# Eight-core four-layer transformer: the first layer's feed-forward branch moved, in float32r halves, into that layer's attention block

**Profiler page.** How to read it: one execution, slowest core, us unless ns; L and a number is a source line. 1 busy time by engine, 2 the same in 40 slices (tenths; PEclk the granted TensorE clock), 3 DMA queues, 4 the chain that set the end, 5 groups by cost and what they waited for, 6 DMA issues and landing times. The chain is left out here.

```text
span 989.0 us, 18865 instructions; the slowest of 8 cores (970.0 to 989.0 us)
## 1 busy us (share of the span) xinstructions
PE 841.2 (85%) x7077; PEld 484.0 (49%) x7077; DVE 624.7 (63%) x1096; ACT 573.1 (58%) x1131; POOL 153.1 (15%) x342
## 2 busy tenths in 40 slices
PE   3499999999897458999999999999839545999957
PEld 2033333333444225566556666666526523777745
DVE  3678888885101648568578787785145662888844
ACT  3067777778532344678688888877514333555522
POOL 0100000000000040001010110010000005878500
PEclk9589999999998668589799999999969966999959
DMA  3214445431000245858867886974000023221100
GB/s 74 79 52 120 117 142 159 139 108 32 1 1 0 98 155 169 235 182 253 232 210 234 270 251 210 268 215 141 1 0 2 0 77 82 59 64 54 41 1 6
DMA packets 117087, 112.09 MB, mean 113 GB/s; under 512 B 20596, under 2 KB 104612, under 8 KB 116996
## 3 DMA queue, kind: packets, MB, share of 16 engines
q1 hardware_dynamic: 112884, 109.63, 37.4%
q10 hardware_dynamic: 4112, 1.25, 0.6%
HBM read 64.71 MB, written 45.91 MB: 112 GB/s over the span
## 5 line engine op out<-in xcount | busy, mean ns | idle before, releaser
L1434 DVE TENSOR_REDUCE l_att_negmax<-psum 128x1 f32<-128x1024 f32 x128 | 155.8, 1224 | 44.6 <-PE psum L1355 44.6
L1481 ACT ACTIVATE l_att_probsT<-psum 128x512 f32<-128x512 f32 x256 | 149.0, 598 | 46.6 <-PE psum L1374 44.8
L1036 DVE TENSOR_REDUCE l_att_negmax<-psum 128x1 f32<-128x1024 f32 x128 | 156.8, 1225 | 4.4
L1108 ACT ACTIVATE l_att_probsT<-psum 128x512 f32<-128x512 f32 x156 | 93.3, 602 | 21.7 <-PE psum L896 18.0
L1034 DVE TENSOR_TENSOR psum<-psum,l_att_bias 128x256 f32<-128x256 f32 (+1 forms) x128 | 52.3, 409 | 82.7 <-PE psum L875 82.4
L1374 PE MATMUL psum<-l_att_qb,l_att_kb 75*128 75x512 bf16 x256 | 97.5, 384 | 0.6 <-ACT l_att_probsT L1481 0.3
L1355 PE MATMUL psum<-l_att_ka,l_att_qa 72*128 72x512 bf16 x256 | 83.2, 409 | 14.8 <-DMA l_att_ka<-l_k_dram 12.6
L1388 PE MATMUL psum<-l_att_probsT,l_att_v 128*32 128x256 f32 x1024 | 81.6, 391 | 0.4 <-issue 0.2
L891 PE MATMUL psum<-ident,l_att_windows 128*128 128x128 f32 x352 | 70.2, 290 | 4.9 <-DMA l_att_q<-l_att_max_rows 3.4
L1120 ACT ACTIVATE l_att_windows<-psum,l_att_negmax 128x256 f32<-128x256 f32 (+1 forms) x128 | 59.2, 463 | 12.5 <-DVE l_att_negmax L1036 12.5
L561 ACT ACTIVATE l_att_probs<-psum,l_att_negmax 128x1024 f32<-128x1024 f32 x32 | 35.7, 1117 | 50.3 <-DVE l_att_negmax L509 50.3
(11 more groups left out here) (380 smaller groups left out, 1544.4 us busy)
## 6 DMA issues: line engine op xcount, KB each, us to landing
l_bias_scratch<-l_att_bias_rows SPq DMA_DIRECT2D x16, 1024.0 KB, 9.3
l_att_bias<-l_bias_scratch SPq DMA_DIRECT2D x16, 1024.0 KB, 9.7
l_band_scratch<-l_att_windows SPq DMA_DIRECT2D x32, 512.0 KB, 5.6
l_att_band<-l_band_scratch SPq DMA_DIRECT2D x16, 1024.0 KB, 7.4
l_bias_scratch<-l_fill SPq DMA_DIRECT2D x8, 384.0 KB
l_band_scratch<-l_fill SPq DMA_DIRECT2D x8, 384.0 KB
l_att_qa<-l_q_dram SPq DMA_DIRECT2D x16, 144.0 KB
l_att_ka<-l_k_dram SPq DMA_DIRECT2D x16, 144.0 KB
```

Of the source, the lines that this page charges most:

```text
L1036: nc.vector.tensor_reduce(negmax[head % 2][:, u:u + 1], flat, AX.X, ALU.max, negate=True).then_inc(maxed, 1)
L1108: nc.scalar.activation(probsT[n % NP][:, half * CH:(half + 1) * CH], turned_bank[half], ACT.Exp).then_inc(probs_ready[half], 1)
L1434: nc.vector.tensor_reduce(negmax[j][:, u:u + 1], score_bank[s % 2].rearrange("p a n -> p (a n)"), AX.X, ALU.max, negate=True).then_inc(max ...
L1481: nc.scalar.activation(probsT[s % NP][:, h * CH:(h + 1) * CH], turned_bank[h], ACT.Exp).then_inc(probs_ready[h], 1)
```

**Timings so far.**

| | before |
|---|---|
| median of 3 runs | 988.53 us (987.79 to 1013.32) |
| profiled execution | 990.83 us, span of its slowest core 989.0 us |
| spans of the 8 cores | 970.0 to 989.0 us, clock 0.898 to 0.916 |
| PE busy | 841.2 us (85%) |
| DVE busy | 624.7 us (63%) |
| ACT busy | 573.1 us (58%) |
| POOL busy | 153.1 us (15%) |

**Reference program.**

```python
x = L0_attn_input_sequence            # 2 x 1024 x 128, float32
xn = _layernorm(x, axis=-1)
s = _L0_attn_ref(xn, L0_attn_w_qkv, L0_attn_w_out)     # 16 heads of 8, softmax over 1024 keys
g = _silu(_L0_ffn_ref(xn, k0, k1, k2, s0, s1, s2))
x = x + s * g

def _L0_ffn_ref(x, k0, k1, k2, s0, s1, s2):            # k*: boolean, 512, 512 and 128 outputs
    def _conn_dense(kernel_bool, x):
        w = jnp.where(kernel_bool, jnp.float32(1.0), jnp.float32(-1.0))
        return x @ w
    h = jnp.concatenate([x, -x], axis=-1)
    h = s0 * _conn_dense(k0, h)
    h = jax.nn.relu(h) * 2
    h = s1 * _conn_dense(k1, h)
    h = jax.nn.relu(h) * 2
    h = s2 * _conn_dense(k2, h)
    return h
```

**Change tried.**

- The feed-forward branch of the first layer leaves its own block. Its three weight matrices, its input and its hidden values become float32r; each activation is held as a high half (rounded to float32r by ScalarE) and a low half (full value less the high half, by GpSimd), and each product is made of two matmuls into the same bank. The last product is made the other way round (features by tokens).
- The first product (16 matmuls) stands ahead of pair 0 of the attention block. The second (64) is spread over the 16 steps of pair 0, four matmuls a step. The third (16) follows pair 0. The nine warm-up matmuls ahead of pair 1 go.
- ScalarE keeps each bank of the first two products twice (full and high), and converts two weight matrices in the norm block, where VectorE did that in the projection block. VectorE makes the attention block's constants, where GpSimd did.
- A small exponential on ScalarE stands at the head of the first layer's attention block, and in the second layer's ahead of its first step, so that its table is loaded there.
- The output projection, the gate, the residual and the turning and joining of later weights become one block.

```diff
-def norm_phase(c, tag, src, out, outT, gain=None, shift=None, src_loaded=None):
+def norm_phase(c, tag, src, out, outT, gain=None, shift=None, src_loaded=None, convert=None):
...
             nc.scalar.activation(rstd[:, :], rstd[:, :], ACT.Sqrt).then_inc(root, 1)
+            if convert is not None:
+                convert(act)
...
+            nc.scalar.activation(table[:, :], c.ident[:, 0:1], ACT.Exp).then_inc(exp_table, 1)
             for n in STEPS:
...
+class EarlyFfn:
...
+        self.up_bank = [c.psum[:, n, :] for n in (4, 5, 6, 7, 2, 3, 6, 7)]
+        self.mid_bank = [c.psum[:, 4 + n % 2, :] for n in range(self.CHUNKS)]
+        self.down_bank = [c.psum[:, 6 + g, :] for g in range(NC)]
+
+    def weight_steps(self, act):
+        act.wait_ge(self.loaded, self.loaded_count)
+        act.wait_ge(self.minus_made, 1)
+        for dst, src in ((self.w1, "l0_k1"), (self.w2, "l0_k2")):
+            self.nc.scalar.activation(dst[:, :, :], self.w[src][:, :, :].bitcast(U8), ACT.Identity, scale=2.0, bias=self.minus[:, 0:1])\
+                .then_inc(self.w12_made, 1)
...
+    def expand(self, pe, n):
+        g, m = divmod(n, self.FK)
+        if n == 0:
+            pe.wait_ge(self.w0_made, 1)
+            pe.wait_ge(self.x_high_made, 1)
+        if n >= 6:
+            pe.wait_ge(self.up_kept, n - 3)
+        weight, cols = self.w0[:, m * P:(m + 1) * P], slice(g * CH, (g + 1) * CH)
+        self.nc.tensor.matmul(self.up_bank[n], weight, self.x_high[:, cols], start=True, stop=False)
+        if n == 0:
+            pe.wait_ge(self.x_low_made, 1)
+        self.nc.tensor.matmul(self.up_bank[n], weight, self.x_low[:, cols], start=False, stop=True).then_inc(self.up, 1)
+
+    def mix(self, pe, n, low):
+        g, m = divmod(n, self.FK)
+        if low == 0:
+            if n == 0:
+                pe.wait_ge(self.w12_made, 2)
+            if m == 0:
+                pe.wait_ge(self.up_kept, self.FK * (g + 1))
+            after(pe, self.mid_kept, n - 1)
+        elif m == 0:
+            pe.wait_ge(self.up_low, self.FK * (g + 1))
+        for k in range(self.FK):
+            last = self.nc.tensor.matmul(self.mid_bank[n], self.w1[:, k, m * P:(m + 1) * P], self.h0[g][:, low, k, :],
+                                         start=(low == 0 and k == 0), stop=(low == 1 and k == self.FK - 1))
+        if low:
+            last.then_inc(self.mid, 1)
+
+    def contract(self, pe, g):
+        pe.wait_ge(self.mid_kept, self.FK * (g + 1))
+        for low in range(2):
+            if low:
+                pe.wait_ge(self.mid_low, self.FK * (g + 1))
+            for k in range(self.FK):
+                last = self.nc.tensor.matmul(self.down_bank[g], self.w2[:, k, :], self.h1[g][:, low, k, :],
+                                             start=(low == 0 and k == 0), stop=(low == 1 and k == self.FK - 1))
+        last.then_inc(self.down, 1)
+
+    def keep_up(self, act, n):
+        g, m = divmod(n, self.FK)
+        if n == 0:
+            act.wait_ge(self.scales_made, 2)
+        act.wait_ge(self.up, n + 1)
+        after(act, self.up_low, n - 1)
+        self.nc.scalar.activation(self.full[n % 2][:, :], self.up_bank[n], ACT.Relu, scale=self.scale[:, 0:1])
+        self.nc.scalar.activation(self.h0[g][:, 0, m, :], self.up_bank[n], ACT.Relu, scale=self.scale[:, 0:1]).then_inc(self.up_kept, 1)
...
+    def rest_up(self, pool, n):
+        g, m = divmod(n, self.FK)
+        pool.wait_ge(self.up_kept, n + 1)
+        self.nc.gpsimd.tensor_tensor(self.h0[g][:, 1, m, :], self.full[n % 2][:, :], self.h0[g][:, 0, m, :].bitcast(F32), ALU.subtract)\
+            .then_inc(self.up_low, 1)
...
-def attention_twice_phase(c, tag, q_dram, k_dram, vh, heads_out, late):
+def attention_twice_phase(c, tag, q_dram, k_dram, vh, heads_out, late, ffn):
...
             def pair(i):
-                if i == 1:
-                    warm_up(c, out_bank, 9)
                 for s in range(TILES):
...
                     if real(n, ALL):
+                        if n == 1:
+                            pe.wait_ge(ffn.up_kept, 6)
                         scores(i, s)
+                    if i == 0:
+                        ffn.mix(pe, s // 2, s % 2)
...
+                if i == 0:
+                    pe.wait_ge(max_kept, 1)
+                    for g in range(NC):
+                        ffn.contract(pe, g)
+
+            for n in range(ffn.CHUNKS):
+                ffn.expand(pe, n)
             every_pair(pe, pair)
...
+                    if i == 0 and s % 2:
+                        ffn.keep_mid(act, s // 2)
+                if i == 0:
+                    for g in range(NC):
+                        ffn.keep_down(act, g)
+
+            nc.scalar.activation(table[:, :], c.ident[:, 0:1], ACT.Exp).then_inc(exp_table, 1)
+            for n in range(ffn.CHUNKS):
+                ffn.keep_up(act, n)
             every_pair(act, pair)
...
+def gate_phase(c, w, wT, turned_weights, heads_out, late, ffn):
...
+            for g in range(NC):
+                for j in range(4):
+                    last = nc.tensor.transpose(c.psum[:, g, j * P:(j + 1) * P], heads_out[:, 4 * g + j, :], c.ident[:, :])
+                last.then_inc(turned, 1)
+            late.wait_steps(pe)
+            for n in range(SLOTS):
+                turn_weight(n)
+            pe.wait_ge(ffn.down_kept, NC)
+            for g in range(NC):
+                for j in range(4):
+                    t = 4 * g + j
+                    last = nc.tensor.transpose(c.psum[:, 2 + g, j * P:(j + 1) * P], ffn.downT[:, t * P:(t + 1) * P], c.ident[:, :])
+                last.then_inc(gate_turned, 1)
+            for g in range(NC):
+                pe.wait_ge(kept, g + 1)
+                for j in range(4):
+                    t = 4 * g + j
+                    last = nc.tensor.matmul(c.psum[:, 4 + g, j * P:(j + 1) * P], headsT[:, t * P:(t + 1) * P], w["l0_out"][:, :],
+                                            start=True, stop=True)
+                last.then_inc(mixed, 1)
+            for n in range(SLOTS, len(turned_weights)):
+                turn_weight(n)
+            pe.wait_ge(weight_kept, len(turned_weights))
...
+            for n in range(SLOTS):
+                dve.wait_ge(weight_turned, (n // 4 + 1) * 4)
+                nc.vector.tensor_copy(turned_weights[n][0], turned_slot(n)).then_inc(weight_kept, 1)
+            for q, scale in ((w["l1_fc1_q"][:, :], w["l1_fc1_s"][:, :]), (w["l1_fc2_q"][:, :, :], w["l1_fc2_s"][:, :, :])):
+                nc.vector.scalar_tensor_tensor(scale, q, -128.0, scale, ALU.add, ALU.mult).then_inc(scaled, 1)
+            nc.vector.tensor_scalar(w["l1_fc2_b"][:, :], w["l1_fc2_b"][:, :], 0.5, None, ALU.mult).then_inc(scaled, 1)
```

More of the change, by code:

```diff
@@ L9 @@
 F32 = mybir.dt.float32
+F32R = mybir.dt.float32r
 BF16 = mybir.dt.bfloat16
@@ L80, in recycle_phase, with load_phase @@
     c.sems.clear()
-def load_phase(c, x_dram, loads, x_loaded, loaded):
+def load_phase(c, x_dram, loads, x_loaded, loaded, minus, minus_made):
     nc = c.nc
@@ L103, in _ @@
             nc.gpsimd.memset(c.ident[:, :], 0.0).then_inc(zeroed, 1)
+            nc.gpsimd.memset(minus[:, :], -1.0).then_inc(minus_made, 1)
             pool.wait_ge(zeroed, 1)
@@ L649, in attention_band_phase @@
         hidden = [[probsT[2 * g + m // 2][:, m % 2 * CH:(m % 2 + 1) * CH] for m in range(FK)] for g in range(NC)]
+        table = c.sb(ctx, f"{tag}_table", [P, 1], F32)
+        exp_table = c.sem(ctx, f"{tag}_exp_table")
         ffn_stat = c.sem(ctx, f"{tag}_ffn_stat")
@@ L1169, in _ @@
                         light_left(head, half)
+            act.wait_ge(exp_table, 1)
             act.wait_ge(ffn_summed, NC)
@@ L1202, in load_steps, with wait_steps, __init__, high_steps @@
             sp.dma_start(dst, src).then_inc(self.loaded, 16)
-    def wait_steps(self, sp):
-        sp.wait_ge(self.loaded, 16 * len(self.loads))
-def attention_twice_phase(c, tag, q_dram, k_dram, vh, heads_out, late):
+    def wait_steps(self, engine):
+        engine.wait_ge(self.loaded, 16 * len(self.loads))
+class EarlyFfn:
+    F = 512
+    FK = F // P
+    CHUNKS = NC * FK
+    def __init__(self, c, ctx, w, loaded, loaded_count):
+        self.c, self.nc, self.w = c, c.nc, w
+        self.loaded, self.loaded_count = loaded, loaded_count
+        F, FK = self.F, self.FK
+        self.w0 = c.sb(ctx, "l0_w0", [P, F], F32R)
+        self.w1 = c.sb(ctx, "l0_w1", [P, FK, F], F32R)
+        self.w2 = c.sb(ctx, "l0_w2", [P, FK, P], F32R)
+        self.minus = c.sb(ctx, "l0_minus", [P, 1], F32)
+        self.scale = c.sb(ctx, "l0_scale", [P, 2], F32)
+        self.x_high, self.x_low = [c.sb(ctx, f"l0_x_{s}", [P, N], F32R) for s in ("high", "low")]
+        self.full = [c.sb(ctx, f"l0_full{j}", [P, CH], F32) for j in range(2)]
+        self.h0 = [c.sb(ctx, f"l0_h0_{g}", [P, 2, FK, CH], F32R) for g in range(NC)]
+        self.h1 = [c.sb(ctx, "l0_h1_0", [P, 2, FK, CH], F32R), self.h0[0]]
+        self.downT = c.sb(ctx, "l0_downT", [P, N], F32)
```

(175 more changed lines are left out.)

47 lines of the change are left out of this document (8 added, 39 removed).

**After the run.** The edit saved 4.2% of the run time.

| | before | after |
|---|---|---|
| median | 988.16 us of 4 runs (985.25 to 1013.32) | 944.47 us of 4 runs (943.33 to 955.51) |
| ratio to before | | 0.9576, 95% interval 0.952 to 0.9633 |
| span of the slowest core, profiled | 989.0 us | 942.3 us |
| spans of the 8 cores | 970.0 to 989.0 us | 932.3 to 942.3 us |
| PE busy | 841.2 us | 804.7 us |

A forecast was written before the change was run, and what follows sets the result against it. The prediction took the kernel, where the change acts, to be bound by its blocks one after another. 988.5 us less 47 in the tail plus 8 given back in attention gave 949.5; it predicted 949 us, range 938 to 965.

The forecast's parts named there:

- The tail: From the last head to the second layer's norm: 58.2 us become a merged block of 11 us, about 47 us less.
- Float32r was taken at the bfloat16 pace: Feed-forward branch in the attention block: 0.22 us per 512-column matmul, so 96 matmuls take 21 us for the old 43.
- The strongest rival: Float32r at float32 pace: 96 matmuls take 83 us against 43, ending near 1010 us; slower by over 2% got 0.03.
- the 43 that the prediction gives: Old float32 feed-forward branch: its matmuls put at 43 us, at 0.87 us per 512-column product.
- Pair 0 was foreseen to go from VectorE's pace to TensorE's: Pair 0: VectorE's 18.90 us gives way to TensorE's 21 us, at full clock if the dense first product raises it.
- 8 us were to be given back in the attention block: Attention block: first-product delays, longer pair 0, third product less warm-up, and slips together return 8 us of the gain.
- The later first scores and the second step's wait for a bank: Start of pair 0: first scores some 2 us later, second wait for the sixth bank, together about 3 us.
- The 16 steps of pair 0: Pair 0: six matmuls a step at full clock are 1.3 us, or 21 us in all, 2 us more.
- The third product in the place of the warm-up: After pair 0: about 5 us with its matmuls, waiting for last keep and low half, less some 4 us warm-up.
- slips and semaphores: Attention block: an allowance of 2 us added to the time given back.
- ScalarE's early table loads counted as nothing and the later layers as unchanged: Table loads and later layers: both taken to add nothing to the sum.
- The sum: Whole kernel: 988.5 less 47 plus 8 gives 949.5 us; predicted 949 us.

**Why the prediction was right.**

The main cause is that the first layer's feed-forward branch no longer has a stretch of its own. From the last head of the attention to the second layer's norm the kernel took 58.0 us before and 9.0 us after (means of eight cores), while the attention block that took the branch in grew from 232.4 to 238.1 us. That is 43 us net of the 44 measured (988.16 to 944.47 us). The branch is cheap in its new place because TensorE had time to spare there: ahead of the first pair of heads (pair 0) it had waited 6.2 us for loads, and in pair 0 it had waited for VectorE at a granted clock of 0.51, which is 1.00 now. With the branch put back into a block of its own, in the new format (float32r, each value held as a high and a low half, with a matmul for each) and with the warm-up matmuls, the kernel took 966.09 us, at a ratio to before of 0.9807 where the change has 0.9576, and those stretches were 24 us longer. With the branch left in pair 0 but in float32 it took 957.72 us, ratio 0.9728, and they were 16 us longer. So both the place and the format count, and the place weighs more.

Point by point:

- **The tail, from the last head to the second layer's norm, was foreseen to fall from 58 to 11 us, 47 less.** It fell to 9.0, 49 less. The mechanism is as told; the merged block was sized 2 us too long. With the turning and joining of weights put back into a block of their own the tail was 12.7 us.
- **Float32r was taken at the bfloat16 pace, 0.22 us for 512 columns.** In the first product the starts are 0.43 us apart at half clock (28.48 and 28.91 us) and 0.23 at full clock (31.12 and 31.35), and 16 matmuls of the third product take 4.09 us. The changed kernel's timeline:

```profile
28.48 0.63 PE L1289 MATMUL psum<-l_x_high,l_w 128*128 128x512 f32 x1
...
28.91 0.63 PE L1292 MATMUL psum<-l_x_low,l_w 128*128 128x512 f32 x1
...
31.12 0.40 PE L1292 MATMUL psum<-l_x_low,l_w 128*128 128x512 f32 x1
...
31.35 0.39 PE L1289 MATMUL psum<-l_x_high,l_w 128*128 128x512 f32 x1
```

  The Trainium skill, "TensorE: Matmul & The Clock Gate", section "Wait — 56ns, not 53.3ns?", gives 215.7 ns from start to start at 512 columns and full clock; the trace is some 17 ns above that for float32r (eleven steps of the third product in 2.56 us). The Trainium skill, "FP8 and Floating Point Precision", section "TensorE Precision Notes", says that true float32 makes four passes through the array; the kernel before agrees with 0.87 us a product (32 records in 13.90 us), four times 0.22. The strongest rival, float32r at float32's pace and about 1010 us, is refuted by these rows. (The old branch, 48 products at that price, is 42 us and not the 43 that the prediction gives; its sum does not use the figure.)
- **Pair 0 was foreseen to go from VectorE's pace to TensorE's, at full clock thanks to the dense product ahead of it.** The pace and the clock came so: clock 0.51 before, 1.00 after, and 0.50 again in the kernel with the branch in its own block, although the same nine warm-up matmuls followed pair 0 there. The reason given is only half shown. The clock did rise within the first product, ahead of pair 0 (the rows above). But in the kernel without the low halves (left out of the computation) it was 0.50 from 35.2 to 38.6 us, inside pair 0, and 1.00 from then on with nothing on TensorE between but pair 0's steps, of four matmuls each there. So the clock can rise on the dense steps too, and with the change it was up before them; no run left out the first product alone. A step took 1.38 us for the 1.3 foreseen; without the low halves it fell to 1.15 us, so it is TensorE that sets it.
- **8 us were to be given back in the attention block.** It was 5.7 as a mean and 6.0 on the slowest core, the term that was most off, and its parts erred both ways. On the slowest core:
  - The later first scores and the second step's wait for a bank were put at 3 us and took 1.9: 1.1 to the first scores (7.37 us for 6.25) and 0.8 by which the second step starts late for the bank (0.61 of it idle in the row below). The first product costs so little because most of it lies in the time in which TensorE had waited for q and k. ScalarE kept a bank every 1.2 to 1.5 us, as foreseen, but GpSimd did not stay below that: its subtractions took 1.26 us each for the 1.19 foreseen, and ScalarE waits 0.2 us for them ahead of every second bank.
  - The 16 steps of pair 0 were put at 2 us more and took 3.8 more (22.3 for 18.5): 1.38 us a step instead of 1.3, and one of 1.63.
  - The third product in the place of the warm-up was put at 1 us more (5 less 4) and took 0.5 (3.93 less 3.4). Its wait for the last low half is only 0.2 us, since ScalarE and GpSimd make the last halves ready while TensorE goes through the twelve matmuls that do not need them.
  - 2 us were set aside for slips and semaphores. The rest of the attention was not longer (203.76 us for 204.00).

  The rows are, in this order, of the kernel before and then of the changed one:

```profile
53.80 3.67 PE L1595 MATMUL psum<-ident 128*128 128x128 f32 x18
```

```profile
34.25 0.69 ACT L1326 ACTIVATE l_full<-psum,l_scale 128x512 f32<-128x512 f32 x1 [0.22 <-POOL l_h L1345]
...
36.81 0.60 PE L1502 MATMUL psum<-l_att_ka,l_att_qa 72*128 72x512 bf16 x2 [0.61 <-ACT l_h L1327]
...
57.75 4.09 PE L1316 MATMUL psum<-l_h,l_w 128*128 128x512 f32 x16
...
58.54 0.68 ACT L1336 ACTIVATE l_h<-psum,l_scale 128x512 fp32r<-128x512 f32 x1
59.30 1.29 POOL L1351 TENSOR_TENSOR l_h<-l_full,l_h 128x512 fp32r<-128x512 f32 x1 [1.48 <-ACT l_h L1336]
...
60.64 0.76 PEld L1316 LDWEIGHTS psum<-l_h,l_w 128*128 128x128 f32 x4 [0.36 <-POOL l_h L1351]
```

  The last half is done at 60.59 us, and the weight load of the thirteenth matmul, which needs it, starts at 60.64 after a wait of 0.36 us. Sixteen starts 0.23 us apart would take 3.7 us; the product takes 3.93 up to the next matmul.
- **ScalarE's early table loads counted as nothing and the later layers as unchanged.** As means of eight cores the second layer took 401.2 us for 399.0, and the last two kept their time on the slowest core (261.38 us for 261.75). The early load in the second layer takes the 1.28 us that it takes anywhere, at a point where TensorE then waits for ScalarE:

```profile
327.97 1.28 ACT L1162 ACT_TABLE_LOAD   x1
...
330.01 0.39 PE L957 MATMUL psum<-l_embk_stack,l_att_q 72*128 72x256 bf16 x2 [1.70 <-ACT l_att_bias_rows L1141]
```

  No run took the loads alone back. What they gain or cost can be hidden in the spread of the second layer's length, 398 to 406 us over the cores of the changed kernel, and stays open.
- **The sum.** 949 us was told, 944.47 measured. Of the difference about two are the tail and about two the attention block, where the errors partly cancelled (the steps of pair 0 too short, the waits and slips too long), so the total came closer than its terms. As means of eight cores the two stretches gave 43.3 us and the second layer took 2.2 back, so that the span fell by 41.2 us (978.6 to 937.4); that the time of the slowest core fell by 44 is within what the second layer's length varies.

**What to carry to other kernels.**

Look for a stretch where one engine runs at half clock because it waits for another: work moved there can cost far less than it does alone, here 6 us instead of 30, and it can raise the clock for the work that was there already (0.51 to 1.00 here). Count a step by the engine that sets it after the move, and check which one it is by taking part of the new work away. When a product ends a stretch, order its matmuls so that those that need the last result come last; here their wait was 0.2 us. No run tried another order.

**What the runs showed that had not been expected.**

- VectorE's maximum over 1024 columns has a duration of 1.22 us in every row, but in the kernel without the low halves fourteen in a row take 16.08 us, 1.15 us each: a step that VectorE sets is shorter than one duration. The kernel before had it already, with 16 in 18.90 us.
- With the branch in a block of its own the first float32r matmuls ran at full clock and the next ones at half (0.50 from 260.9 to 264.3 us). The timeline of that kernel has starts 0.24 us apart, then 0.42, directly behind the thin end of the attention, with no idle time of TensorE between them:

```profile
260.39 0.40 PE L1292 MATMUL psum<-l_x_low,l_w 128*128 128x512 f32 x1
260.63 0.39 PE L1289 MATMUL psum<-l_x_high,l_w 128*128 128x512 f32 x1
...
261.23 0.63 PE L1289 MATMUL psum<-l_x_high,l_w 128*128 128x512 f32 x1
261.65 0.63 PE L1292 MATMUL psum<-l_x_low,l_w 128*128 128x512 f32 x1
```

  So a dense stretch that follows a thin one can start at full clock and still run at half a moment later. That the thin stretch is the reason is not shown by a run.
- Nine warm-up matmuls ahead of pair 1 were of no use to pair 0, which stood before them. With the change the clock rises during the first product, 16 matmuls of the branch itself, ahead of pair 0, at the price of 1.1 us to the first scores and 0.8 us to the second ones, which wait for a bank.
